# A mixture of experts at the end of a vision tower: the add of the routed results to the accumulator moves from VectorE to GpSimd

## The chip, the cores and the metric

The kernel runs on one core of a Trainium2 chip. The metric is the device time of one execution in microseconds (us), the median of several runs. TensorE (PE) multiplies matrices, VectorE (DVE), ScalarE (ACT) and GpSimd (POOL) work on tiles in SBUF, SyncE (SP) starts DMA transfers. Each engine carries out its own instructions in order, and they wait for each other by semaphores.

## The reference

The tower embeds 64 images into 2304 tokens of width 192, runs two layers and normalises after each part. The change lies in the last part, a mixture of experts with a shared network beside it:

```python
def _L1_ffn_ref(x, router_w, w_gate, w_up, w_down, ws_gate, ws_up, ws_down, sg_w, sg_b):
    ...
    probs = jax.nn.softmax(x @ router_w, axis=-1)
    gates, idx = jax.lax.top_k(probs, TOPK_ROUTED)
    gates = gates / jnp.sum(gates, axis=-1, keepdims=True)
    ...
    g = jax.nn.silu(jnp.einsum('bsd,edh->bseh', x, w_gate))
    u = jnp.einsum('bsd,edh->bseh', x, w_up)
    expert_out = jnp.einsum('bseh,ehd->bsed', g * u, w_down)
    routed = jnp.einsum('bse,bsed->bsd', dense_g, expert_out)
    shared = jax.nn.silu(x @ ws_gate) * (x @ ws_up) @ ws_down
    alpha = jax.nn.sigmoid(x @ sg_w + sg_b)
    return alpha * shared + (1.0 - alpha) * routed
...
h = _layernorm(h + _L1_ffn_ref(h, ...), axis=-1)
```

## The kernel before

The 2304 tokens are 18 tiles of 128, handled in six groups (`iters`) of three tiles. TensorE makes the shared network of groups 0 to 3 first, then the 43 sorted expert tiles, whose rows an indirect DMA puts into `results`, one row for each of a token's two experts, and then the shared network of groups 4 and 5. While that last part runs, SyncE fetches the two results of each token into `h_rows` and `rows_2`, in the order 0, 4, 5, 1, 2, 3 of groups (`late_order`). GpSimd adds the two (`add_pair`), and VectorE adds that sum to the accumulator `acc` (`add_results`), takes the statistics of the groups that are complete (`finish`), and in between multiplies the gate and up products of TensorE (`multiply`). The gate and up products of a chunk write the banks that the chunk two before it wrote, so they wait for its `multiply`. GpSimd also raises the variances to the power -1/2 (`out_pow`), and ScalarE normalises.

Of the kernel before, what the change touches and what calls it, by code (L numbers as in the profile page):

```python
# [10 lines left out]
ALU = mybir.AluOpType  # L11
# [7 lines left out]
D = 192  # L19
# [1686 lines left out]
def moe_stage(nc, kept, psum, ident, neg_half, name, rings, h_rows, rows_2, dst, w_gu, w_router, sg_bias, w_dn_shared,  # L1706
# [5 lines left out]
    sh, iters, ahead = HID // P, TOK // MW, 4  # L1712
    x_near, x_far, out_ring, signals = 7, 5, 4, 8
    x_ring = x_near + x_far
    late_order = [0, *range(ahead, iters), *range(1, ahead)]
# [7 lines left out]
    with Sems(nc, name, kept) as S, ExitStack() as ctx:  # L1723
        def sb(nm, shape, dt=F32):
            return ctx.enter_context(nc.sbuf_tensor(f"{name}_{nm}", shape, dt))
# [7 lines left out]
        acc = sb("acc", [P, NT, D])  # L1733
# [53 lines left out]
        @block.sync  # L1787
        def _(sp):
            for s in range(2):
                sp.wait_ge(S[f"rows_scattered{s}"], 16 * NT)  # L1790
            sp.wait_ge(S["combined"], 3 * (ahead - 1))
            for j in range(SLOT_TILES):
                if j == x_near:
                    sp.wait_ge(S["combined"], 3 * ahead)
                if j >= x_ring:
                    placed(sp, j - x_ring)
                sp.dma_start(x_in[j % x_ring][:, :], sorted_rows[j * P:(j + 1) * P, :]
                             ).then_inc(S[f"x_loaded{j % x_ring}"], 16)
            sp.wait_ge(S["residual_kept"], 2)
            sp.wait_ge(S["combined"], 3 * ahead)  # L1800
            all_placed(sp)
            for i in late_order:
                now = slice(3 * i, 3 * i + 3)
                for s, rows_ in enumerate((h_rows, rows_2)):
                    sp.dma_start(rows_[:, now, 0:D],  # L1805
                                 results[s * TOK + i * MW:s * TOK + (i + 1) * MW, :].rearrange("(t p) n -> p t n", p=P)
                                 ).then_inc(S[f"results_loaded{i}"], 16)
            for i in range(iters - 1):
                sp.wait_ge(S["y_ready"], 3 * i + 3)
                sp.dma_start(dst(i), acc[:, 3 * i:3 * i + 3, :]).then_inc(S["y_stored"], 16)  # L1810
            for t in range(3):
                n = 3 * (iters - 1) + t
                sp.wait_ge(S["last_y_ready"], t + 1)
                sp.dma_start(dst(iters - 1)[:, t, :], acc[:, n, :]).then_inc(S["y_stored"], 16)
            sp.wait_ge(S["y_stored"], 16 * (iters + 2))

        @block.gpsimd
        def _(pool):
            def out_pow(i):
                now = slice(3 * i, 3 * i + 3)  # L1820
                pool.wait_ge(S["var_ready"], 2 * i + 2)
                nc.gpsimd.tensor_tensor(rstd[:, now], var_eps[:, now], neg_half[:, :], ALU.pow
                                        ).then_inc(S["rstd_ready"], 1)
                pool.wait_ge(S["rstd_ready"], i + 1)
                nc.gpsimd.tensor_tensor(shift[:, now], minus_mean[:, now], rstd[:, now], ALU.mult
                                        ).then_inc(S["shift_ready"], 1)

            def last_pow(t):
                n = 3 * (iters - 1) + t
                pool.wait_ge(S["last_var_ready"], t + 1)  # L1830
                nc.gpsimd.tensor_tensor(rstd[:, n:n + 1], var_eps[:, n:n + 1], neg_half[:, 0:1], ALU.pow
                                        ).then_inc(S["last_rstd_ready"], 1)

            nc.gpsimd.memset(ones[:, :], 1.0).then_inc(S["ones_ready"], 1)
            nc.gpsimd.memset(upto_e[:, :, :], 1.0).then_inc(S["ones_ready"], 1)
            nc.gpsimd.iota(iota128[:, :], pattern=[[P, NT]], base=0, channel_multiplier=0,
                           allow_small_or_imprecise_dtypes=True)
            nc.gpsimd.iota(iota_tiles[:, :], pattern=[[1, SLOT_TILES]], base=0, channel_multiplier=0,
                           allow_small_or_imprecise_dtypes=True)
            pool.wait_ge(S["ones_ready"], 2)  # L1840
            nc.gpsimd.affine_select(out=before_p[:, :], in_=ones[:, :], compare_op=ALU.is_gt, fill=0.0,
                                    base=0, pattern=[[1, P]], channel_multiplier=-1)
            nc.gpsimd.affine_select(out=upto_e[:, :, :], in_=upto_e[:, :, :], compare_op=ALU.is_ge, fill=0.0,
                                    base=0, pattern=[[1, EXPERTS], [-1, EXPERTS]], channel_multiplier=0
                                    ).then_inc(S["constants_ready"], 1)
            for s, rows_ in enumerate((h_rows, rows_2)):
                nc.gpsimd.iota(rows_[:, :, D:D + 1].bitcast(U32), pattern=[[P, NT], [0, 1]], base=s * TOK,
                               channel_multiplier=1).then_inc(S["ids_placed"], 1)
                nc.gpsimd.memset(rows_[:, :, D + 2:ROW], 0.0).then_inc(S["ids_placed"], 1)
            for p in range(2):  # L1850
                nc.gpsimd.memset(hid_b[p][:, :], 0.0).then_inc(S["hid_b_cleared"], 1)
            pool.wait_ge(S["ids_placed"], 4)
            pool.wait_ge(pads_written, 32)
            pool.wait_ge(S["rows_copied"], iters)
            pool.wait_ge(S["weights_placed"], 2)
            for s, rows_ in enumerate((h_rows, rows_2)):
                pool.wait_ge(S["slot_ready"], s + 1)
                for t in range(NT):
                    nc.gpsimd.indirect_dma_start(
                        out=sorted_rows, out_offset=bass.IndirectOffsetOnAxis(ap=slot[:, s, t:t + 1], axis=0),  # L1860
                        in_=rows_[:, t, :], in_offset=None).then_inc(S[f"rows_scattered{s}"], 16)
            for j in range(SLOT_TILES):
                pool.wait_ge(S["out_ready"], j + 1)
                nc.gpsimd.indirect_dma_start(  # L1864
                    out=results,
                    out_offset=bass.IndirectOffsetOnAxis(ap=x_in[j % x_ring][:, D:D + 1].bitcast(U32), axis=0),
                    in_=out[j % out_ring], in_offset=None).then_inc(S[f"result_placed{j % signals}"], 16)
            def add_pair(i):
                now = slice(3 * i, 3 * i + 3)
                pool.wait_ge(S[f"results_loaded{i}"], 32)  # L1870
                nc.gpsimd.tensor_tensor(rows_2[:, now, 0:D], rows_2[:, now, 0:D], h_rows[:, now, 0:D], ALU.add  # L1871
                                        ).then_inc(S["results_added"], 1)

            add_pair(0)
            add_pair(ahead)
            add_pair(ahead + 1)
            for i in range(1, ahead):
                add_pair(i)
                out_pow(i - 1)
            out_pow(ahead - 1)  # L1880
            out_pow(ahead)
            for t in range(3):
                last_pow(t)
# [235 lines left out]
        def _(dve):  # L2119
# [150 lines left out]
                nc.vector.tensor_copy(hid_a[j % 2][:, :], ps[:, 0:P])  # L2270
                nc.vector.tensor_copy(hid_b[j % 2][0:DB, :], ps[0:DB, P:2 * P]).then_inc(S["hid_turned_copied"], 1)

            def add_results(i):
                now = slice(3 * i, 3 * i + 3)
                dve.wait_ge(S["results_added"], late_order.index(i) + 1)
                if i < ahead:
                    dve.wait_ge(S["combined"], 3 * i + 3)
                else:
                    dve.wait_ge(S["residual_kept"], i - ahead + 1)
                nc.vector.tensor_tensor(acc[:, now, :], acc[:, now, :], rows_2[:, now, 0:D], ALU.add  # L2280
                                        ).then_inc(S["sum_ready"], 1)

            def statistics(ts):
                for t in ts:
                    nc.vector.bn_stats(stats[:, t, :], acc[:, t, :]).then_inc(S["stats_ready"], 1)  # L2285
# [59 lines left out]
                    copy_hidden(s - 1)  # L2345
            for c in range(4):
                multiply(ahead, c)
            add_results(0)
            finish(0)
            multiply(ahead, 4)  # L2350
            add_results(ahead)
            multiply(ahead, 5)
            add_results(ahead + 1)
            for c in range(sh):
                multiply(ahead + 1, c)
                if 1 <= c + 1 < ahead:
                    add_results(c + 1)
                    finish(c + 1)
            combine(ahead)
            finish(ahead)  # L2360
# [554 lines left out]
```

## Time and profile before

| what | value |
|---|---|
| time, median of 3 runs | 949.94 us (947.64 to 950.16) |
| the profiled execution's own time | 946.2 us |
| its span | 944.5 us |
| PE busy | 836.1 us (89% of the span) |
| DVE busy | 547.4 us (58%) |
| ACT busy | 459.5 us (49%) |
| POOL busy | 406.2 us (43%) |

The span is the stretch of the trace from the first to the last instruction. The changed operations lie between 902 and 920 us of it. A row of the timeline gives the start, the duration, engine, line, operation, what is written and read with shapes, how many instructions the row holds, and in brackets the idle time of the engine before it with what ended it.

### The profile page before, as it was taken

Reading aid. Unit: us, or ns where it says so; the run is one execution under the profiler, and the core shown is the slowest. Engines: PE = TensorE matmul, PEld = TensorE weight load, DVE = VectorE, ACT = ScalarE, POOL = GpSimd, SP = SyncE. Lnnn points to the kernel's source line nnn. Section 1 sums busy time; section 2 is a strip of 40 time slices with the busy share of each in tenths; the row PEclk is TensorE's granted clock in tenths of the full one; section 3 lists DMA queues with packets and bytes.
Section 4 is the critical chain, followed back from the end, with each engine's and each line's share of the span. In section 5 each row is a group of like instructions: output and inputs, shape, how many; then the busy total and the mean of one; then the engine's idle time right before and its main releaser. Section 6 shows DMA issues by size and latency. Waiting matters only on the chain. (4 is left out here: it accounts for less than half of the span.)

```text
span 944.5 us, 20900 instructions
## 1 busy us (share of the span) xinstructions
PE 836.1 (89%) x7535; PEld 752.9 (80%) x7535; DVE 547.4 (58%) x1467; ACT 459.5 (49%) x1148; POOL 406.2 (43%) x471
## 2 busy tenths in 40 slices
PE   5999999999997999979999889988899339999985
PEld 5989998899985777768999867777579339899875
DVE  1336565455665888873834258988664012666573
ACT  1236555555552778843455357777261001455441
POOL 3435444344454344442422267778403730244451
PEclk9999999999999999987999989999799769999998
DMA  9710101111010221217000026332001211233151
GB/s 298 250 48 20 30 26 35 39 30 30 25 35 14 44 50 29 29 11 186 1 1 1 1 61 136 66 66 42 5 0 39 77 39 30 73 100 102 60 190 41
DMA packets 103492, 55.76 MB, mean 59 GB/s; under 512 B 67200, under 2 KB 94192, under 8 KB 103392
## 3 DMA queue, kind: packets, MB, share of 16 engines
q1 hardware_dynamic: 98384, 43.63, 19.0%
q0 software_dynamic: 3792, 7.84, 2.4%
q10 hardware_dynamic: 1216, 2.95, 1.0%
q8 instruction: 63, 1.03, 0.5%
q14 instruction: 37, 0.30, 0.1%
HBM read 29.81 MB, written 13.97 MB: 46 GB/s over the span
## 5 line engine op out<-in xcount | busy, mean ns | idle before, releaser
L925 POOL TENSOR_TENSOR attn_prob<-attn_prob,attn_recip 100x432 f32<-100x432 f32 x64 | 58.6, 915 | 75.3 <-DVE attn_recip L1302 75.0
L1864 POOL DMA_INDIRECT results<-moe_hid_shared x43 | 41.2, 957 | 90.8 <-ACT moe_hid_shared L2081 90.8
L444 POOL TENSOR_TENSOR attn_prob_x<-attn_prob,attn_recip 100x864 f32<-100x864 f32 x32 | 52.7, 1646 | 52.6 <-DVE attn_recip L753 52.6
L2056 ACT ACTIVATE moe_silu<-psum 128x384 f32<-128x384 f32 x36 | 17.6, 488 | 85.1 <-PE psum L107 47.1
L1588 ACT ACTIVATE mlp_hid<-psum,columns 128x384 f32<-128x384 f32 x72 | 38.1, 580 | 41.4 <-PE psum L96 41.4
L2236 DVE TENSOR_TENSOR moe_hid_shared<-psum,moe_silu 128x384 f32<-128x384 f32 x36 | 19.9, 554 | 58.5 <-remote 35.7
L1054 PEld LDWEIGHTS psum<-attn_prob_t,attn_values 108*64 108x64 f32 x1024 | 40.0, 144 | 12.8 <-ACT attn_prob_t L1173 7.7
L2471 PE MATMUL psum<-embed_w_tok,embed_patches 128*128 128x192 f32 x216 | 39.5, 348 | 10.2 <-DMA embed_w_tok<-in_tok_w 5.7
L2471 PEld LDWEIGHTS psum<-embed_w_tok,embed_patches 128*128 128x128 f32 x216 | 38.5, 205 | 10.7 <-DMA embed_w_tok<-in_tok_w 5.7
L1054 PE MATMUL psum<-attn_prob_t,attn_values 108*64 108x36 f32 x1024 | 42.1, 229 | 5.5 <-ACT attn_prob_t L1173 2.8
L1027 PE MATMUL psum<-attn_keys_a,attn_q_a 128*64 128x288 f32 x256 | 46.2, 440 | 0.0
L1166 ACT ACTIVATE attn_prob<-attn_prob 100x432 f32<-100x432 f32 x64 | 36.5, 571 | 15.9 <-POOL attn_prob L932 15.4
L1297 DVE TENSOR_REDUCE attn_row_sum<-attn_prob 100x12 f32<-100x432 f32 x64 | 38.0, 595 | 9.0 <-ACT attn_prob L1166 8.8
L103 PE MATMUL psum<-ring_a_hi,w_gu_a_hi 128*128 128x384 f32 x36 | 14.8, 412 | 31.8 <-DVE moe_hid_shared L2236 17.1
L1037 PE MATMUL psum<-ident,attn_prob 100*108 100x100 f32 x256 | 35.2, 262 | 8.5 <-POOL attn_prob L925 8.5
L1541 PE MATMUL psum<-mlp_w_dn_s,mlp_hid 128*128 128x192 f32 (+2 forms) x306 | 42.6, 290 | 0.0
L1541 PEld LDWEIGHTS psum<-mlp_w_dn_s,mlp_hid 128*128 128x128 f32 x306 | 42.0, 191 | 0.0
L430 POOL TENSOR_TENSOR attn_rstd<-attn_var_eps,neg_half 128x1 f32<-128x1 f32 x18 | 10.2, 569 | 71.4 <-DVE attn_var_eps L765 71.4
L680 ACT ACTIVATE attn_z_t<-psum 128x432 f32<-128x432 f32 (+2 forms) x32 | 16.2, 507 | 50.6 <-PE psum L560 50.5
L932 POOL TENSOR_TENSOR attn_prob<-attn_prob,attn_row_max 100x432 f32<-100x432 f32 x32 | 29.2, 913 | 24.5 <-DVE attn_row_max L1286 24.5
L570 PE MATMUL psum<-w_o,attn_z_t 128*128 128x192 f32 x216 | 38.7, 329 | 0.9 <-ACT attn_z_t L680 0.6
L547 PE MATMUL psum<-ident,attn_prob_x 100*72 100x100 f32 x384 | 38.4, 249 | 0.0
(470 smaller groups left out, 2835.6 us busy)
## 6 DMA issues: line engine op xcount, KB each, us to landing
embed_patches<-in_x SPq DMA_DIRECT2D x8, 768.0 KB, 23.8
sorted_rows<-mlp_pad_zeros SPq DMA_DIRECT2D x1, 4214.0 KB, 16.6
moe_hid_shared<-sorted_rows SPq DMA_DIRECT2D x43, 98.0 KB
attn_v<-attn_v_tok SPq DMA_DIRECT2D x16, 216.0 KB
attn_values<-attn_v_tok SPq DMA_DIRECT2D x96, 27.0 KB
side_raw_a<-in_w_gu_dram SPq DMA_DIRECT2D x8, 288.0 KB, 3.2
side_raw_b<-in_w_gu_dram SPq DMA_DIRECT2D x16, 144.0 KB, 3.3
h_rows<-results SPq DMA_DIRECT2D x6, 288.0 KB, 5.3
```

Source lines behind the costliest of these rows:

```text
L444: nc.gpsimd.tensor_tensor(prob_x[k % 2][:, :, :, :], prob[k % 3][:, :, :].rearrange("p h (a n) -> p h a n", a=1) .to_broadcast([QP, HEADS, ...
L547: last = nc.tensor.transpose(bank(3 + p)[0:UNIT, n * P:n * P + QP], prob_x[k % 2][:, 4 * p + n, :, :].rearrange("p a n -> p (a n)"), ident ...
L570: last = nc.tensor.matmul(out_ps, z_t[:, c, at:at + P], w_o[:, c, :], start=(c == 0), stop=(c == chunks - 1))
L925: nc.gpsimd.tensor_tensor(pr, pr, recip[k % 2][:, :].rearrange("p (h a) -> p h a", a=1) .to_broadcast([QP, HEADS, SEQ]), ALU.mult).then_in ...
L1027: last = nc.tensor.matmul(ps[64 * a:64 * a + 64, h0:h1, :], q[g % 2][:, at:at + 64], keys[g % 2][:, :, at:at + SEQ], start=True, stop=True)
L1054: last = nc.tensor.matmul(ps[r:r + 64, n // 2, a * SEQ:(a + 1) * SEQ], v[:, n, :], prob_t[k % 2][:, n, a, :], start=True, stop=True)
L1166: nc.scalar.activation(prob[k % 3][:, :, :], prob[k % 3][:, :, :], ACT.Exp).then_inc(S["exp_done"], 1)
L1297: nc.vector.tensor_reduce(row_sum[:, :], prob[k % 3][:, :, :], axis=AX.X, op=ALU.add).then_inc(S["sum_ready"], 1)
L1541: last = nc.tensor.matmul(bank(3 + t)[:, 0:w.shape[1]], hid_step(n)[:, t * MT:(t + 1) * MT], w, start=(n == 0), stop=(n == 17), skip_group ...
L1588: nc.scalar.activation(hid_step(n), bank(n % 3)[:, 0:MW], ACT.Gelu, bias=b_up[:, c:c + 1]).then_inc(S["gelu_done"], 1)
L1864: nc.gpsimd.indirect_dma_start(out=results, out_offset=bass.IndirectOffsetOnAxis(ap=x_in[j % x_ring][:, D:D + 1].bitcast(U32), axis=0), in ...
L2471: last = nc.tensor.matmul(out_bank(t), patches[:, t, c, :], w_tok[:, c, :], start=(c == 0), stop=(c == chunks - 1))
```

## The change

The add of a group's sum of two results to the accumulator, one operation of 128 partitions by 576 elements for each group, is issued by GpSimd right behind the add that makes the sum. It has the same waits as before. VectorE's program loses the six operations and keeps the waits for `sum_ready` in `finish` and `combine`.

```diff
--- before.py
+++ after.py
@@ -1870,6 +1870,13 @@
                 pool.wait_ge(S[f"results_loaded{i}"], 32)
                 nc.gpsimd.tensor_tensor(rows_2[:, now, 0:D], rows_2[:, now, 0:D], h_rows[:, now, 0:D], ALU.add
                                         ).then_inc(S["results_added"], 1)
+                if i < ahead:
+                    pool.wait_ge(S["combined"], 3 * i + 3)
+                else:
+                    pool.wait_ge(S["residual_kept"], i - ahead + 1)
+                pool.wait_ge(S["results_added"], late_order.index(i) + 1)
+                nc.gpsimd.tensor_tensor(acc[:, now, :], acc[:, now, :], rows_2[:, now, 0:D], ALU.add
+                                        ).then_inc(S["sum_ready"], 1)
 
             add_pair(0)
             add_pair(ahead)
@@ -2270,16 +2277,6 @@
                 nc.vector.tensor_copy(hid_a[j % 2][:, :], ps[:, 0:P])
                 nc.vector.tensor_copy(hid_b[j % 2][0:DB, :], ps[0:DB, P:2 * P]).then_inc(S["hid_turned_copied"], 1)
 
-            def add_results(i):
-                now = slice(3 * i, 3 * i + 3)
-                dve.wait_ge(S["results_added"], late_order.index(i) + 1)
-                if i < ahead:
-                    dve.wait_ge(S["combined"], 3 * i + 3)
-                else:
-                    dve.wait_ge(S["residual_kept"], i - ahead + 1)
-                nc.vector.tensor_tensor(acc[:, now, :], acc[:, now, :], rows_2[:, now, 0:D], ALU.add
-                                        ).then_inc(S["sum_ready"], 1)
-
             def statistics(ts):
                 for t in ts:
                     nc.vector.bn_stats(stats[:, t, :], acc[:, t, :]).then_inc(S["stats_ready"], 1)
@@ -2345,16 +2342,12 @@
                     copy_hidden(s - 1)
             for c in range(4):
                 multiply(ahead, c)
-            add_results(0)
             finish(0)
             multiply(ahead, 4)
-            add_results(ahead)
             multiply(ahead, 5)
-            add_results(ahead + 1)
             for c in range(sh):
                 multiply(ahead + 1, c)
                 if 1 <= c + 1 < ahead:
-                    add_results(c + 1)
                     finish(c + 1)
             combine(ahead)
             finish(ahead)
```

## Rows read from the trace of the kernel before

**Rows 1.** Timeline of TensorE: start us, duration us, instruction, idle time before it.
```profile
919.73 0.44 PE L103 MATMUL psum<-moe_x_a_hi,w_gu_a_hi 128*128 128x384 f32 x1 [0.59 <-DVE moe_hid_shared L2236]
...
921.57 11.86 PE L1944 MATMUL psum<-w_dn_shared,moe_hid_shared 128*128 128x192 f32 x72
```

**Rows 2.** Timeline of GpSimd in the same stretch.
```profile
902.46 1.43 POOL L1871 TENSOR_TENSOR rows<-rows,h_rows 128x576 f32<-128x576 f32 x1 [5.14 <-DMA rows<-results]
...
913.99 0.87 POOL L1822 TENSOR_TENSOR moe_rstd<-moe_var_eps,neg_half 128x3 f32<-128x3 f32 x1 [0.17 <-DVE moe_slot_f L2300]
914.94 0.20 POOL L1825 TENSOR_TENSOR moe_slot_f<-moe_slot_f,moe_rstd 128x3 f32<-128x3 f32 x1
```

**Rows 3.** Timeline of VectorE in the same stretch.
```profile
909.19 2.04 DVE L2280 TENSOR_TENSOR moe_acc<-moe_acc,rows 128x576 f32<-128x576 f32 x1 [0.86 <-POOL rows L1871]
...
917.00 0.74 DVE L2280 TENSOR_TENSOR moe_acc<-moe_acc,rows 128x576 f32<-128x576 f32 x1
...
919.13 1.13 DVE L2236 TENSOR_TENSOR moe_hid_shared<-psum,moe_silu 128x384 f32<-128x384 f32 x2
```

## The prediction

> Where the change acts, the last third of the mixture's shared network, TensorE sets the end, but it is held by VectorE: a pair of gate and up products may start only when VectorE has multiplied the pair two before it. In the row at 919.73 TensorE stood 0.59 us for that multiply, and from there it runs through to the down products without another stop [rows 1]. So the end moves with the moment at which VectorE gets to the fourth multiply of the last tile group, 919.13 us [rows 3].
>
> The change takes six adds of 0.74 us off VectorE, one of them held to 2.04 us [rows 3]. If nothing else moved, the stops of TensorE would shrink by up to about 3 us. But each statistics block needs its sum, and VectorE works in order, so a multiply behind a block waits for the sum too. GpSimd now makes these sums, and it is slower: one such add took it 1.43 us, and it already makes six [rows 2]. Twelve adds are 17.2 us. Between them stand two power steps of 1.15 us each (913.99 to 915.14), 2.3 us, and six hand-overs of 0.08 us (the gap before 914.94), 0.5 us [rows 2]. The first pair starts at 902.46, so the sum that the last block before the fourth multiply needs is there at 922.5. The block takes 1.39 us (917.74 to 919.13), so the multiply starts at 923.9 in place of 919.13: 4.7 us later [rows 3]. That all lies on the path. I add 0.3 us for operations that GpSimd and VectorE hold up in each other, as the 2.04 us add suggests.
>
> The strongest way to an end that isn't slower: GpSimd's records are rough, and if an add really took it half of the 1.43 us, its chain would be done near 914, VectorE would never wait, and the saved adds would bring 947 us.
>
> TensorE stands about 2.5 us before each of the last pairs, and might lose some clock; that is the upper end of the range.
>
> I predict 955.0 us, with a range of 951.5 to 959.0 us; chances: faster 0.05, within 0.3% 0.13, slower 0.82.

## The result and the profile after

The kernel with the change takes 952.75 us (median of 20 runs, 950.41 to 956.57), the kernel before 948.79 us (20 runs, 943.59 to 952.76). The ratio is 1.0052, with a 95% interval of 1.0038 to 1.0067: slower by 3.6 to 6.4 us. The profiled execution has a span of 952.4 us.

The timeline of GpSimd after the change, in the late stretch (start us, duration us, instruction, idle time before it):

```profile
905.33 1.44 POOL L1871 TENSOR_TENSOR rows<-rows,h_rows 128x576 f32<-128x576 f32 x1 [5.32 <-DMA rows<-results]
906.91 1.43 POOL L1878 TENSOR_TENSOR moe_acc<-moe_acc,rows 128x576 f32<-128x576 f32 x1
...
915.76 1.39 POOL L1878 TENSOR_TENSOR moe_acc<-moe_acc,rows 128x576 f32<-128x576 f32 x1
917.11 0.89 POOL L1822 TENSOR_TENSOR moe_rstd<-moe_var_eps,neg_half 128x3 f32<-128x3 f32 x1
...
918.24 1.41 POOL L1871 TENSOR_TENSOR rows<-rows,h_rows 128x576 f32<-128x576 f32 x1
...
923.82 1.41 POOL L1878 TENSOR_TENSOR moe_acc<-moe_acc,rows 128x576 f32<-128x576 f32 x1
```

The new line is L1878. From the first add to the end of the last one, 19.9 us, GpSimd has no idle time that the view shows in brackets: it has become a closed chain. Before, it waited between its adds for fetches, as in the row below from the kernel before, and for VectorE [rows 2].

```profile
905.23 1.42 POOL L1871 TENSOR_TENSOR rows<-rows,h_rows 128x576 f32<-128x576 f32 x1 [1.34 <-DMA rows<-results]
```

VectorE after the change:

```profile
900.95 0.56 DVE L2243 TENSOR_TENSOR moe_hid_shared<-psum,moe_silu 128x384 f32<-128x384 f32 x1 [3.67 <-PE psum L107]
...
908.38 0.88 DVE L2282 BATCH_NORM_STATS2 moe_picked<-moe_acc 128x6 f32<-128x192 f32 x3 [1.66 <-POOL moe_acc L1878]
...
917.19 0.88 DVE L2282 BATCH_NORM_STATS2 moe_picked<-moe_acc 128x6 f32<-128x192 f32 x3 [4.19 <-POOL moe_acc L1878]
...
918.38 1.29 DVE L2288 TENSOR_SCALAR moe_var_eps<-moe_picked 128x3 f32<-128x3 f32 x1
919.59 0.15 DVE L2297 TENSOR_SCALAR moe_slot_f<-moe_picked 128x3 f32<-128x3 f32 x1
919.66 0.54 DVE L2243 TENSOR_TENSOR moe_hid_shared<-psum,moe_silu 128x384 f32<-128x384 f32 x1
...
925.26 0.88 DVE L2282 BATCH_NORM_STATS2 moe_picked<-moe_acc 128x6 f32<-128x192 f32 x3 [1.03 <-POOL moe_acc L1878]
...
926.79 0.56 DVE L2243 TENSOR_TENSOR moe_hid_shared<-psum,moe_silu 128x384 f32<-128x384 f32 x1
...
943.51 0.38 DVE L2308 TENSOR_SCALAR moe_acc<-moe_acc,moe_picked,moe_rstd 128x192 f32<-128x192 f32 x1 [0.65 <-POOL moe_rstd L1831]
```

The row at 900.95 is the first multiply of group 4, the one at 926.79 the fourth of group 5. Each of the four statistics blocks (L2282) of groups 0 to 3 now stands waiting for GpSimd's sum, for 1.66, 4.19, 1.04 and 1.03 us, and the multiplies (L2243) stand behind them. The add of 0.74 us that was at 917.00 is gone [rows 3].

TensorE's only stops in the stretch, with two more of its rows, and its clock. The row at 921.68 is one of the slow products; the row at 927.65 begins the last pair (a pair is the gate and up products of a chunk, ten products). Rows of neighbouring products overlap, so what one product takes is the distance between two starts. The second view gives, for stretches of time, the busy time of each engine and the mean granted clock (1.00 is 2.4 GHz):

```profile
910.34 0.45 PE L103 MATMUL psum<-moe_x_a_hi,w_gu_a_hi 128*128 128x384 f32 x1 [0.82 <-DVE moe_hid_shared L2243]
...
920.25 0.45 PE L103 MATMUL psum<-moe_x_a_hi,w_gu_a_hi 128*128 128x384 f32 x1 [4.44 <-DVE moe_hid_shared L2243]
...
921.68 0.52 PE L104 MATMUL psum<-moe_x_a_lo,w_gu_a_hi 128*128 128x384 f32 x1
...
924.28 0.69 PE L103 MATMUL psum<-moe_x_a_hi,w_gu_a_hi 128*128 128x384 f32 x1 [1.12 <-DVE moe_hid_shared L2243]
...
927.65 0.46 PE L103 MATMUL psum<-moe_x_a_hi,w_gu_a_hi 128*128 128x384 f32 x1
```

```profile
core 0: us, PE busy (x) PEld busy (x) DVE busy (x) ACT busy (x) POOL busy (x), PEclk, DMA share, GB/s
898.00:910.00 12.00, 10.96 (x62) 10.38 (x61) 3.82 (x13) 3.36 (x7) 5.57 (x6) 1.00 0.68 214
910.00:920.00 10.00, 5.48 (x30) 5.16 (x30) 4.08 (x12) 2.67 (x6) 9.49 (x9) 1.00 0.39 119
920.00:930.00 10.00, 8.62 (x34) 8.06 (x34) 5.80 (x21) 5.39 (x13) 7.06 (x9) 0.66 0.26 89
```

Before, TensorE stopped five times for 0.43 to 0.76 us, 3.1 us in all, and the longest of these stops was:

```profile
911.75 0.45 PE L103 MATMUL psum<-moe_x_a_hi,w_gu_a_hi 128*128 128x384 f32 x1 [0.76 <-DVE moe_hid_shared L2236]
```

After the change it stops three times, 6.4 us in all. After the stop of 4.44 us and four more products its clock fell: the mean is 0.66 between 920 and 930 us, and some fifteen of the twenty products of the two pairs behind it took 0.30 to 0.32 us (1.2 GHz) in place of 0.17.

To compare runs that reach this stretch at different times, I use one measure throughout, the late stretch: from the start of VectorE's first multiply of group 4 to the start of its last normalise. The two rows of the kernel before are:

```profile
898.25 0.56 DVE L2236 TENSOR_TENSOR moe_hid_shared<-psum,moe_silu 128x384 f32<-128x384 f32 x1 [3.67 <-PE psum L107]
...
935.58 0.38 DVE L2311 TENSOR_SCALAR moe_acc<-moe_acc,moe_picked,moe_rstd 128x192 f32<-128x192 f32 x1 [0.66 <-POOL moe_rstd L1831]
```

It is 898.25 to 935.58 before, 37.3 us, and 900.95 to 943.51 after, 42.6 us: 5.2 us longer, which lies within the interval of the ratio. Each stretch comes from one profiled execution. The other 2.7 us of the difference between the two spans lie ahead of the first multiply, where the change does nothing.

### The profile page after: what moved, and what is told of

Its sections match the earlier page's. It is cut to its first block and busy times, and to the rows that moved or that the text cites. A ratio compares the mean times of both kernels' runs of the same rounds, so it can differ in the third digit from the quotient of the medians.

```text
span 952.4 us, 20900 instructions
## 1 busy us (share of the span) xinstructions
PE 837.0 (88%) x7535; PEld 754.5 (79%) x7535; DVE 542.8 (57%) x1461; ACT 458.7 (48%) x1148; POOL 412.6 (43%) x477
## 3 DMA queue, kind: packets, MB, share of 16 engines
q8 instruction: 63, 1.03, 0.5%
## 5 line engine op out<-in xcount | busy, mean ns | idle before, releaser
L2243 DVE TENSOR_TENSOR moe_hid_shared<-psum,moe_silu 128x384 f32<-128x384 f32 x36 | 19.9, 555 | 61.5 <-remote 36.5
L1541 PE MATMUL psum<-mlp_w_dn_s,mlp_hid 128*128 128x192 f32 (+2 forms) x306 | 42.6, 290 | 0.0
```

The lines of the kernel that those rows point to most:

```text
L1541: last = nc.tensor.matmul(bank(3 + t)[:, 0:w.shape[1]], hid_step(n)[:, t * MT:(t + 1) * MT], w, start=(n == 0), stop=(n == 17), skip_group ...
```

## Experiments

### All twelve adds on GpSimd, the sums of groups 4 and 5 last

```diff
             add_pair(0)
-            add_pair(ahead)
-            add_pair(ahead + 1)
             for i in range(1, ahead):
                 add_pair(i)
                 out_pow(i - 1)
+            add_pair(ahead)
+            add_pair(ahead + 1)
             out_pow(ahead - 1)
```

The semaphore counts follow this order.

> GpSimd makes all twelve adds as in the changed kernel, the same work in the same stretch, but the sums of groups 4 and 5, for which no statistics wait, come after those of groups 0 to 3; the fetches keep their order. I measure the late stretch on VectorE, from the first multiply of group 4 to the last normalise: 37.3 us before, 42.6 us after the change. Theory (a multiply stands behind statistics that wait for their place in GpSimd's chain): the sum of group 3 comes about 3.7 us earlier (four adds of 1.4 us fewer ahead of it, less some wait for the fetch of group 1), so the stretch is about 38.9 us and the time 3 to 4 us under the changed kernel, near that of before. Rival 1 (the sheer load on GpSimd, and what it holds up on VectorE through a shared access to SBUF): load and overlap are the same, so the stretch stays at 42 to 43 us.

Measured: ratio to the kernel before 1.0093 (1.0076 to 1.011), so slower than the changed kernel, and a late stretch of 43.3 us (896.14 to 939.43). Both expectations miss, mine by 4 us, the rival's by 0.3 us. The fourth multiply of group 5 did come early, 24.7 us behind the first of group 4 (25.8 in the changed kernel), but less early than forecast (25.8 less 3.7, or 22.1 us). GpSimd waited 3.07 us for the fetch of group 1, and a small operation of the last statistics took 1.26 us in place of 0.17, beside the add of group 4 that now ran at that time: here the load on GpSimd did put this multiply off by 1.1 us. And a new wait stood behind it. GpSimd, VectorE and ScalarE of this kernel:

```profile
907.30 1.43 POOL L1872 TENSOR_TENSOR rows<-rows,h_rows 128x576 f32<-128x576 f32 x1 [3.07 <-DMA rows<-results]
```

```profile
919.61 1.26 DVE L2289 TENSOR_SCALAR moe_var_eps<-moe_picked 128x3 f32<-128x3 f32 x1
...
920.86 1.03 DVE L2244 TENSOR_TENSOR moe_hid_shared<-psum,moe_silu 128x384 f32<-128x384 f32 x2
928.28 0.56 DVE L2244 TENSOR_TENSOR moe_hid_shared<-psum,moe_silu 128x384 f32<-128x384 f32 x1 [6.40 <-ACT moe_silu L2064]
```

```profile
926.46 1.42 ACT L2116 ACTIVATE moe_acc<-moe_acc,moe_slot_f,moe_rstd 128x192 f32<-128x192 f32 x3 [5.16 <-POOL moe_slot_f L1826]
927.78 0.47 ACT L2064 ACTIVATE moe_silu<-psum 128x384 f32<-128x384 f32 x1
```

I had left the power step of group 3 behind the sums of groups 4 and 5. ScalarE's normalising of group 3 (L2116) waits for it 5.16 us, and the last silu (L2064) stands behind that in ScalarE's order. It is the same trap on another engine, built by the experiment, so the run doesn't tell the theories apart. The profiled execution (950.22 us) is also the fastest of six. The others are 2.8 to 7 us longer, at a mean granted clock of 0.949 to 0.954 against 0.959 here; where they lose the time no trace shows.

### Statistics behind the multiplies, adds on GpSimd

```diff
-            for c in range(4):
-                multiply(ahead, c)
+            for i in (ahead, ahead + 1):
+                for c in range(sh):
+                    multiply(i, c)
             finish(0)
-            multiply(ahead, 4)
-            multiply(ahead, 5)
-            for c in range(sh):
-                multiply(ahead + 1, c)
-                if 1 <= c + 1 < ahead:
-                    finish(c + 1)
-            combine(ahead)
+            combine(ahead, [0])
+            finish(1)
+            combine(ahead, [1])
+            finish(2)
+            combine(ahead, [2])
+            finish(3)
             finish(ahead)
```

ScalarE normalises groups 0 to 3 behind its last silu, and GpSimd makes all its adds ahead of the power steps.

> The changed kernel with the adds on GpSimd, but VectorE makes all twelve multiplies of groups 4 and 5 first and the statistics of groups 0 to 3 between the combines behind them; ScalarE's normalising and GpSimd's powers move behind accordingly. Theory (VectorE's order makes the multiplies wait for GpSimd, and with them TensorE): TensorE's stops of 0.82, 4.44 and 1.12 us go and its clock stays at full speed, so the late stretch falls from 42.6 to about 34.3 us (37.3 of before less the 3.1 us of stops that it had), 3 us under the kernel before. Rival 1 (GpSimd's load is the price wherever it is waited for): the last sums still come 20 us after the first fetch, so the stretch stays over 40 us.

Measured: ratio 0.9959 (0.9943 to 0.9976), 943.58 us against 948.33 us. Faster than the kernel before. The late stretch is 33.4 us (898.21 to 931.62), 9.2 us under the changed kernel. GpSimd and TensorE:

```profile
902.64 1.43 POOL L1871 TENSOR_TENSOR rows<-rows,h_rows 128x576 f32<-128x576 f32 x1 [5.36 <-DMA rows<-results]
...
919.04 1.42 POOL L1878 TENSOR_TENSOR moe_acc<-moe_acc,rows 128x576 f32<-128x576 f32 x1
```

```profile
898.00:910.00 12.00, 12.00 (x71) 12.00 (x70) 3.90 (x7) 3.44 (x7) 7.08 (x5) 1.00 0.89 274
910.00:920.00 10.00, 10.00 (x61) 10.00 (x60) 4.90 (x16) 1.97 (x4) 9.43 (x8) 1.00 0.10 30
```

GpSimd makes the same twelve adds at the same 1.41 to 1.44 us each and is as busy between 910 and 920 us (9.43 us here, 9.49 in the changed kernel), but TensorE is busy throughout, at full clock. The load on GpSimd alone costs nothing in this order.

### The same order, adds on VectorE

The edit is that of the last experiment, on the kernel before, with each `add_results(i)` right ahead of its `finish(i)` and those of groups 4 and 5 behind `finish(0)`.

> Control: the kernel before, adds on VectorE, with the same later place of statistics, normalising and powers. Theory: its five stops of TensorE (0.43 to 0.76 us, 3.1 us in all) were multiplies behind adds and statistics, so they go and the late stretch falls from 37.3 to 34.3 us; VectorE now has 10 us of adds and statistics to make during 11.7 us of down products and may give up to 1 us of that back. If TensorE's stops had another cause, the stretch stays at 37 us.

Measured: ratio 1.000 (0.9979 to 1.002), late stretch 37.25 us (899.19 to 936.44). TensorE's stops before the pairs did go, as the theory says, but I had put the return at 1 us at most and it was all 3 us. VectorE here:

```profile
918.75 0.75 DVE L2278 TENSOR_TENSOR moe_acc<-moe_acc,rows 128x576 f32<-128x576 f32 x1
...
920.88 1.42 DVE L2278 TENSOR_TENSOR moe_acc<-moe_acc,rows 128x576 f32<-128x576 f32 x2
...
922.54 0.75 DVE L2278 TENSOR_TENSOR moe_acc<-moe_acc,rows 128x576 f32<-128x576 f32 x1
```

```profile
920.00:930.00 10.00, 8.69 (x49) 7.53 (x47) 9.76 (x41) 4.27 (x9) 3.90 (x7) 1.00 0.18 61
```

VectorE is busy 9.76 of 10 us between 920 and 930 and now sets the end itself: TensorE waits for it before each of the down products' last four groups of twelve, for 0.61, 0.33, 0.18 and 1.58 us. With this order the move of the adds to GpSimd is worth 37.25 - 33.41 = 3.8 us less time, and the timed medians, 947.35 and 943.58 us, say the same; with the order of the kernel before it costs 5.2 us.

### Products that keep TensorE busy while it waits

```diff
+                    if i == iters - 1:
+                        for _ in range({3: 20, 4: 8, 5: 4}.get(c, 0)):
+                            nc.tensor.matmul(bank(6)[:, 0:MW], w_gu.a_hi[:, gate_col(c)], x.a_hi[:, toks],
+                                             start=True, stop=True)
                     if n >= 2:
                         pe.wait_ge(S["hid_ready"], n - 1)
```

> The changed kernel with 20, 8 and 4 additional products into an unused bank ahead of the last three pairs of TensorE, where it stands waiting; their results are never read. They keep TensorE's clock at full speed: in the changed kernel the pairs before the last ran at 0.32 us a product after a stop of 4.44 us, the others at 0.17. Theory: the clock hid under the wait for the multiply of the last statistics, which was done at 927.35 us when TensorE came to it at 927.85, so the late stretch shortens by 0.5 us only, 42.6 to 42.1. Rival 2 (the loss of clock is a main part of the price): the slow pairs took 2.8 us more than at full clock, so the stretch shortens by 2 to 3 us.

Measured: ratio 1.0064 (1.0042 to 1.0086), late stretch 42.7 us (899.29 to 941.99). The clock:

```profile
910.00:920.00 10.00, 8.93 (x52) 8.61 (x51) 3.62 (x11) 2.78 (x6) 9.49 (x9) 1.00 0.31 97
920.00:930.00 10.00, 8.91 (x51) 8.27 (x50) 6.01 (x20) 5.29 (x12) 5.81 (x8) 1.00 0.28 96
```

The chain of work that ended last of this kernel (start us, duration us, what):

```profile
922.55 1.42 POOL moe_acc L1878
...
924.00 0.42 DVE moe_picked L2286 x2
...
925.53 0.57 DVE moe_hid_shared L2247
...
926.14 0.44 PE psum L103
```

The clock was at full speed throughout and the stretch was no shorter: the last pair started 26.85 us behind the first multiply (926.14), against 26.70 in the changed kernel (927.65). What the clock had cost can be read from the wait before that pair. In the changed kernel it started 0.30 us behind the end of the fourth multiply, since the slow products held TensorE that long; here it started 0.04 us behind it, so 0.26 us came back. This doesn't show in the stretch, since in this execution GpSimd's first add came 0.2 us later and its chain was 0.2 us longer. The two slow pairs had taken about 2.4 us more than at full clock by their rows, so the rival, which has 2 to 3 us come back, falls. The chain runs from GpSimd's last needed sum over the statistics and the fourth multiply to TensorE's last pair.

### Fetches and sums in the order of groups

```diff
-    late_order = [0, *range(ahead, iters), *range(1, ahead)]
+    late_order = [*range(iters)]
...
             add_pair(0)
-            add_pair(ahead)
-            add_pair(ahead + 1)
             for i in range(1, ahead):
                 add_pair(i)
                 out_pow(i - 1)
             out_pow(ahead - 1)
+            add_pair(ahead)
+            add_pair(ahead + 1)
```

> The changed kernel with the fetches and the sums in the order 0, 1, 2, 3, 4, 5 of groups, and GpSimd's power step for group 3 ahead of the sums of groups 4 and 5. GpSimd's twelve adds and six power steps are the same, and so is VectorE's program. Theory (only what stands ahead of the sum of group 3 in GpSimd's chain counts): from the first multiply of group 4, the first add starts at 4.5 us, eight adds of 1.48 us and two power steps of 1.13 us end at 18.6, the statistics take 1.4, so the fourth multiply of group 5 starts at about 20.1 us in place of 25.8 in the changed kernel and 20.9 before; no wait of TensorE over 1.5 us, full clock, and a late stretch of 36.5 to 37.5 us (42.6 changed, 37.3 before); the time is then that of before or up to 1 us less. Rival (GpSimd's load and what it holds up on VectorE): the same load costs the same, 42 to 43 us.

Measured: late stretch 36.9 us (898.37 to 935.23), and the fourth multiply of group 5 starts 20.4 us behind the first of group 4 (20.1 expected, 25.8 in the changed kernel). GpSimd, with the end of the fourth sum, and behind it the sums that nobody waits for yet:

```profile
902.89 1.43 POOL L1871 TENSOR_TENSOR rows<-rows,h_rows 128x576 f32<-128x576 f32 x1 [5.46 <-DMA rows<-results]
...
915.80 1.41 POOL L1878 TENSOR_TENSOR moe_acc<-moe_acc,rows 128x576 f32<-128x576 f32 x1
...
919.85 1.43 POOL L1871 TENSOR_TENSOR rows<-rows,h_rows 128x576 f32<-128x576 f32 x1
```

```profile
919.39 0.44 PE L103 MATMUL psum<-moe_x_a_hi,w_gu_a_hi 128*128 128x384 f32 x1 [1.12 <-DVE moe_hid_shared L2243]
```

In the traces the same adds on the same engine cost 5.7 us less once the sum of group 3, the last one that is awaited, is the fourth of the six and not the sixth. In the timed runs the ratio to the kernel before is 1.0019 (1.0001 to 1.0037), where the changed kernel has 1.0052: about 3 us come back. The sheer load as the main price falls, since it is the same in both. But I had expected the time of before or up to 1 us less, and the runs are 0.1 to 3.5 us slower than before, though the stretch in the trace is 0.5 us shorter. The profiled execution is the fastest of its ten (945.95 us, median 947.52 us), so what these 0.1 to 3.5 us are stays open; a small price of the load is not ruled out.

## Why the prediction was right

I forecast 955.0 us from 949.94 us, 5.1 us or 0.5% slower; measured were 952.75 us and a ratio of 1.0052 (1.0038 to 1.0067), 4.9 us. The main cause: VectorE works in order, and its multiplies, for which TensorE waits, stand behind statistics that wait for sums. GpSimd now makes these sums in a closed chain of twelve adds of 1.4 us and two power steps, and the last sum that is awaited, that of group 3, ends the chain. With the same adds on GpSimd but the statistics moved behind the multiplies, the late stretch (first multiply of group 4 to the last normalise) fell from 42.6 to 33.4 us, 37.3 being that of before, and the time to a ratio of 0.9959 to the kernel before. With only the order of fetches and sums changed, so that the sums of groups 4 and 5 come last, the stretch fell to 36.9 us and the ratio to 1.0019 (1.0001 to 1.0037). That is 0.1 to 3.5 us over the time of before, and what these are is not shown.

The steps, with times counted from the first multiply of group 4. A pair is the ten gate and up products of a chunk, and the fourth multiply of group 5 is the one that TensorE's last pair awaits:

- That the end is set by the fourth multiply of group 5: held. In the changed kernel the last pair started 0.30 us behind the end of this multiply, and with products filling TensorE's waits 0.04 us behind it; from there TensorE ran on to the end without a stop.
- The chain on GpSimd, twelve adds, two power steps and hand-overs, 20.0 us by the rows of before: measured 19.9 us (905.33 to 925.23).
- The rival that an add on GpSimd really takes half of its recorded 1.43 us: it falls. VectorE's statistics, which wait for the sums, started 0.03 to 0.04 us behind the recorded ends of the adds.
- The multiply starts 4.7 us later: measured 4.96 us (20.88 before, 25.84 after). The first add started 0.17 us later, the way from the last sum to the multiply took 1.56 us in place of 1.39, and the chain was 0.1 us shorter than forecast.
- 0.3 us for operations that the two engines hold up in each other: missed, the term is 0 on the path. GpSimd's adds took 1.39 to 1.44 us all along. A small operation at the end of VectorE's statistics took 1.29 and 1.26 us in place of 0.17, which put off the second and third multiply by 1.1 us each, but not the fourth, whose statistics overlap no add. That the sum still came out is in part luck: in the trace 0.26 us for the slow clock stand where these 0.3 us had been put.
- TensorE stands about 2.5 us before each of the last pairs: missed. The stops were 4.44, 1.12 and 0 us. The sums of groups 4 and 5, four adds that no statistics need, stand ahead of the sum of group 1. So the second multiply of group 5, the first one behind that sum, already came 3.1 us later than before, and TensorE has its long stop there.
- The clock as the upper end of the range: TensorE did fall to 1.2 GHz after the stop of 4.44 us, and some fifteen products took 0.30 to 0.32 us in place of 0.17. It cost little at the end: most of it lay in time in which TensorE would have waited anyway. The last pair started at 927.65 us, 0.30 us behind the end of the multiply (927.35), where in the kernel before it started 0.04 us behind it, so 0.26 us of the 5.2 us are the clock's. With TensorE kept at full clock by additional products, this gap was 0.04 us again.
- The saved adds bring 3 us if GpSimd were fast enough: not tested as such. But with the statistics later and the adds still on VectorE the kernel was no faster (ratio 1.000, 0.9979 to 1.002): the 3.1 us of stops went and came back, since VectorE was then busy 9.76 of 10 us and set the end. Only both together, statistics later and adds on GpSimd, gave 0.9959.

GpSimd's add took 1.43 us against 0.74 us on VectorE, 1.93 times as long. The Trainium skill (GPSIMD Engine Reference, Elementwise — side-by-side cycle accounting) gives 1.96 for an fp32 add of two tensors with 2048 elements; this trace agrees.

## What to carry to other kernels

A second engine that is idle half of the time isn't free: what counts is whether the result is awaited by an engine that works in order, and what stands behind that wait. Look at how many of the moved operations stand ahead of the last result that is awaited, and put those that nobody needs yet behind it. The same move cost 5.2 us where multiplies for TensorE stood behind the awaited sums, and gained 3.8 us where they stood ahead of them.

When you put such operations last, look at what else they now stand ahead of. With the sums of groups 4 and 5 behind that of group 3 but ahead of its power step, ScalarE waited 5.16 us for that step, and the kernel was slower than with the change alone (ratio 1.0093 to the kernel before).

A lower granted clock behind a long stop need not cost what the slow products add up to. Here two slow pairs took about 2.4 us longer, and the end moved by about 0.3 us. Ask whether TensorE would have waited for something else in that time.

## What the runs showed of the hardware

A tiny operation can be held until a long one of the other engine ends. VectorE's TENSOR_SCALAR of 128x3 elements at 918.38 us took 1.29 us and ended 0.02 us behind GpSimd's add, which ran from 918.24 to 919.65 us; it took 0.17 us where no add ran. The multiply that reads PSUM and SBUF took 0.54 to 0.56 us with or without an add on GpSimd beside it, and the statistics proper (BATCH_NORM_STATS2) 0.88 us for three in both cases. GpSimd's add, which had come first, wasn't lengthened. The Trainium skill (SBUF — State Buffer, Who interferes with whom) calls the pair of SBUF ports that VectorE and GpSimd share an exclusive lock, kept for the whole instruction by whoever starts first. It names `tensor_scalar` among the operations that can take the pair, in a two-port mode and if its operands allow that mode, and instructions with at most one SBUF input outside these modes as those that don't contend. The trace agrees on each of these rows.
